# Attention by pairs of heads in a graph network kernel, with scores alternating between the array's halves

**Trace summary.** The page is one execution under the profiler, slowest core; times in us unless marked ns, Lnnn a source line. Parts: engine busy times, 40 slices in busy tenths (PEclk is TensorE's granted clock), DMA queues, the critical chain, the costliest instruction groups (busy, mean ns, idle before and its releaser), DMA issues.

```text
span 634.9 us, 9473 instructions
## 1 busy us (share of the span) xinstructions
PE 607.2 (96%) x3522; PEld 569.1 (90%) x3522; DVE 410.6 (65%) x790; ACT 272.3 (43%) x466; POOL 197.8 (31%) x203
## 2 busy tenths in 40 slices
PE   3899999999999989999999999999979999999996
PEld 2799999999998988888999999988869999988875
DVE  6899996767777657878887754432687333535255
ACT  4332235333353447787525555522355333524202
POOL 4148888864199954434101000000020000000004
PEclk9799999999999989999999999999989999999998
DMA  9996566699974691000265344444251444353002
GB/s 237 391 191 122 103 129 115 130 208 230 239 177 122 100 152 35 1 1 1 35 165 111 85 138 157 138 144 140 67 99 34 133 133 132 134 178 121 1 1 99
DMA packets 107931, 78.23 MB, mean 123 GB/s; under 512 B 46329, under 2 KB 101476, under 8 KB 107504
## 3 DMA queue, kind: packets, MB, share of 16 engines
q1 hardware_dynamic: 95872, 62.21, 36.8%
q0 software_dynamic: 11808, 15.42, 13.4%
q10 hardware_dynamic: 208, 0.03, 0.0%
HBM read 70.68 MB, written 6.96 MB: 122 GB/s over the span
## 4 chain that ended last, share of the span: by engine, by line
PE 88%; DVE 7%; ACT 3%; DMA 1%; issue 1%; SPq 0%; DVEq 0%; ACTq 0%
PE ps L1135 27%; PE ps L1137 26%; PE ps L1136 26%; PE ps L1240 3%; PE ps L1329 1%; DVE stats L771 1%; DMA x_sb<-in_x_dram 1%; DVE x_sb L1057 1%; DVE a_lo L811 1%; PE ps L1172 1%; PE ps L1399 1%; DVE b_lo L1048 1%; DVE ps L758 1%; PE ps L1344 0%; ACT ring_hi L499 0%
## 5 line engine op out<-in xcount | busy, mean ns | idle before, releaser
L1135 PE MATMUL ps<-a_hi,ring_hi 128*128 128x384 f32 (+1 forms) x352 | 120.2, 341 | 0.5 <-ACT idx L569 0.5
L1136 PE MATMUL ps<-a_hi,ring_lo 128*128 128x384 f32 (+1 forms) x352 | 118.9, 338 | 0.0
L1137 PE MATMUL ps<-a_lo,ring_hi 128*128 128x384 f32 (+1 forms) x352 | 118.7, 337 | 0.0
L765 DVE TENSOR_TENSOR ring_lo<-raw,ring_hi 128x1024 fp32r<-128x1024 f32 (+2 forms) x56 | 67.2, 1219 | 57.4 <-ACT ring_hi L494 57.3
L417 POOL DMA_INDIRECT cells<-rows,place x48 | 74.9, 1561 | 33.7 <-DVE rows L873 19.4
L494 ACT ACTIVATE ring_hi<-raw 128x1024 fp32r<-128x1024 f32 (+2 forms) x56 | 57.6, 1048 | 58.4 <-PE ps L1137 58.4
L767 DVE TENSOR_TENSOR ring_lo<-ps,ring_hi 128x1024 fp32r<-128x1024 f32 x56 | 67.4, 1203 | 4.8 <-ACT ring_hi L499 4.6
L758 DVE STREAM_TRANSPOSE ps<-raw 128x1024 f32<-128x1024 f32 x56 | 70.0, 1252 | 0.3
L1135 PEld LDWEIGHTS ps<-a_hi,ring_hi 128*128 128x128 f32 (+1 forms) x352 | 66.9, 190 | 0.9 <-ACT idx L569 0.6
L1136 PEld LDWEIGHTS ps<-a_hi,ring_lo 128*128 128x128 f32 (+1 forms) x352 | 67.0, 190 | 0.1
L1137 PEld LDWEIGHTS ps<-a_lo,ring_hi 128*128 128x128 f32 (+1 forms) x352 | 66.9, 190 | 0.1
(11 more groups left out here) (215 smaller groups left out, 1299.9 us busy)
## 6 DMA issues: line engine op xcount, KB each, us to landing
raw<-in_L_gnn_W_dram SPq DMA_DIRECT2D x22, 512.0 KB, 3.7
raw<-in_L_gnn_W_self_dram SPq DMA_DIRECT2D x16, 512.0 KB, 4.5
raw<-in_L_gnn_W_neigh_dram SPq DMA_DIRECT2D x16, 512.0 KB, 5.2
cells<-d_act POOLq DMA_DIRECT2D x3, 1729.5 KB, 10.1
raw<-in_L_gnn_wq_dram SPq DMA_DIRECT2D x32, 128.0 KB, 5.9
raw<-in_L_gnn_wiq_dram SPq DMA_DIRECT2D x32, 128.0 KB, 5.5
raw<-in_L_gnn_wk_dram SPq DMA_DIRECT2D x32, 128.0 KB, 2.7
raw<-in_L_gnn_wik_dram SPq DMA_DIRECT2D x32, 128.0 KB, 2.9
```

Of the source, the lines that this page charges most:

```text
L765: eng.tensor_tensor(d, r, as32(h), ALU.subtract).then_inc(w_lo, 1)
L1135: eng.matmul(out_, l[0], r[0], start=first, stop=False)
L1136: eng.matmul(out_, l[1], r[0], start=False, stop=False)
L1137: return eng.matmul(out_, l[0], r[1], start=False, stop=last)
```

**Timings so far.**

| what | value |
|---|---|
| median of 3 runs | 635.53 us |
| the profiled execution | 636.81 us |
| its span | 634.9 us |
| TensorE busy | 607.2 us, 96% of the span |
| VectorE, ScalarE, GpSimd busy | 410.6, 272.3, 197.8 us |
| attention on TensorE, from the third head's scores to the output projection | 241.60 to 309.87 us |

**Reference program.**

```python
q2 = (q @ wiq.T + biq).reshape(N, H, D).transpose(1, 0, 2)   # N = 384, H = 16, D = 64
k2 = (k @ wik.T + bik).reshape(N, H, D).transpose(1, 0, 2)
v2 = (v @ wiv.T + biv).reshape(N, H, D).transpose(1, 0, 2)
mask = _build_mask(edge_index, edge_type, edge_type_weights, x.dtype)
scores = jnp.einsum('hnd,hmd->hnm', q2, k2) * scale + mask[None]
attn = jax.nn.softmax(scores, axis=-1)
out = jnp.einsum('hnm,hmd->hnd', attn, v2)
out = out.transpose(1, 0, 2).reshape(N, OUT_F)
return out @ wo.T + bo
```

**Patch.** Two heads form a pair. Their six score products of one node tile are issued in one block, alternating between partitions 0 to 63 and 64 to 127, into two PSUM banks of their own, and the blocks have two sets of banks. One reciprocal serves a pair. Both heads' outputs use one PSUM bank; VectorE copies each, with its bias, to SBUF, and GpSimd splits the pair into high and low. The order of work on TensorE, VectorE, ScalarE and GpSimd is a new one, by pairs, with the exponentials of a pair's third tile a slot after those of the other two. Four probability buffers take the place of three.

```diff
-    AHEAD = 3
+    AHEAD = 4
...
GpSimd
-            for h in range(H):
+            def scale_probs(h):
                 for t in range(NT):
-                    eng.wait_ge(rinv_ready, h + 1)
+                    eng.wait_ge(rinv_ready, h // 2 + 1)
                     eng.tensor_scalar(prob(h, t), prob(h, t), stat(rinv, h, t), 1.0, ALU.mult,
                                       ALU.mult).then_inc(p_ready, 1)
+            def split_heads(g):
+                eng.wait_ge(o_even, g + 1)
+                eng.wait_ge(o_odd, g + 1)
+                eng.tensor_copy(q2[0][:, g, :], heads_out[g % 2]).then_inc(o_hi, 1)
+                eng.wait_ge(o_hi, g + 1)
+                eng.tensor_tensor(q2[1][:, g, :], heads_out[g % 2], as32(q2[0][:, g, :]),
+                                  ALU.subtract).then_inc(o_lo, 1)
+            for g in range(H // 2):
+                if g >= 2:
+                    split_heads(g - 2)
+                scale_probs(2 * g)
+                scale_probs(2 * g + 1)
+            split_heads(H // 2 - 2)
+            split_heads(H // 2 - 1)
...
ScalarE
-                    for h in range(H):
-                        if h:
-                            heads_hi(h - 1, (h - 1) // 2, (h - 1) % 2)
-                        if h + 1 < H:
-                            probs_hi(h + 1, (h + 1) % 2)
-                        if h + AHEAD < H:
-                            exps(h + AHEAD)
-                    heads_hi(H - 1, (H - 1) // 2, (H - 1) % 2)
+                    for t in range(NT - 1):
+                        exp_of(1, t, 0)
+                        exp_of(1, t, 1)
+                    probs_hi(0, 0)
+                    for g in range(H // 2):
+                        probs_hi(2 * g + 1, 1)
+                        if g + 1 < H // 2:
+                            exp_of(g + 1, 2, 0)
+                            exp_of(g + 1, 2, 1)
+                        if g + 2 < H // 2:
+                            exp_of(g + 2, 0, 0)
+                            exp_of(g + 2, 0, 1)
+                        if g + 1 < H // 2:
+                            probs_hi(2 * g + 2, 0)
+                        if g + 2 < H // 2:
+                            exp_of(g + 2, 1, 0)
+                            exp_of(g + 2, 1, 1)
...
VectorE
+            def row_sums(g):
+                eng.wait_ge(exp_done, 2 * NT * (g + 1))
+                c = 2 * g % AHEAD * NT
+                eng.reciprocal(rinv[:, c:c + 2 * NT], rs[:, c:c + 2 * NT]).then_inc(rinv_ready, 1)
...
+            def head_out(g, p, out_sem):
+                r = slice(D * p, D * p + D)
+                eng.wait_ge(pv_up, 2 * g + p + 1)
+                if g >= 2:
+                    eng.wait_ge(o_lo, g - 1)
+                b = ROWS["iv"] + g
+                eng.tensor_scalar(heads_out[g % 2][r, :], ps[r, 7, 0:N], bias[r, b:b + 1], None,
+                                  ALU.add).then_inc(out_sem, 1)
...
+                    mask_block(1, 0)
+                    row_sums(0)
+                    mask_block(1, 1)
+                    mask_block(1, 2)
                     probs_lo(0, 0)
+                    for g in range(H // 2):
+                        if g:
+                            head_out(g - 1, 1, o_odd)
+                        probs_lo(2 * g + 1, 1)
+                        if g + 2 < H // 2:
+                            mask_block(g + 2, 0)
+                        head_out(g, 0, o_even)
+                        if g + 1 < H // 2:
+                            row_sums(g + 1)
+                        if g + 2 < H // 2:
+                            mask_block(g + 2, 1)
+                            mask_block(g + 2, 2)
+                        if g + 1 < H // 2:
+                            probs_lo(2 * g + 2, 0)
+                    head_out(H // 2 - 1, 1, o_odd)
...
TensorE
-            def scores(h):
-                r = slice(D * (h % 2), D * (h % 2) + D)
-                for t in range(NT):
-                    if h >= 1:
-                        eng.wait_ge(sc_read, (h - 1) * NT + t + 1)
-                    mm3(ps[:, t, 0:N], [q[r, h // 2, t * P:(t + 1) * P] for q in q2], [k[r, h // 2, :] for k in k2],
-                        True, True).then_inc(sc_up, 1)
+            def score_block(g, t):
+                n = NT * g + t
+                bank = 2 * (n % 2)
+                if n >= 2:
+                    eng.wait_ge(sc_read, 2 * (n - 1))
+                for j, (a, b) in enumerate(((0, 0), (1, 0), (0, 1))):
+                    for p in range(2):
+                        r = slice(D * p, D * p + D)
+                        mm = eng.matmul(ps[:, bank + p, 0:N], q2[a][r, g, t * P:(t + 1) * P], k2[b][r, g, :],
+                                        start=j == 0, stop=j == 2)
+                        if j == 2:
+                            mm.then_inc(sc_up, 1)
...
-                    for h in range(H):
-                        if h + AHEAD < H:
-                            scores(h + AHEAD)
-                        if h + 1 < H:
-                            turn_probs(h + 1)
-                        attend(h, h % 2)
+                    for g in range(H // 2):
+                        turn_probs(2 * g + 1)
+                        if g + 2 < H // 2:
+                            score_block(g + 2, 0)
+                        attend(2 * g, 0)
+                        if g + 2 < H // 2:
+                            score_block(g + 2, 1)
+                            score_block(g + 2, 2)
+                        if g + 1 < H // 2:
+                            turn_probs(2 * g + 2)
+                        attend(2 * g + 1, 1)
```

More of the change, by code:

```diff
@@ L121, in gnn_stack @@
         stage = wedge[0:G, :, :].rearrange("p t n -> p (t n)")
-        prob_tiles = [tmp[:, j * NT * N:(j + 1) * NT * N] for j in range(2)] + [prob_own[:, :]]
+        prob_tiles = [tmp[:, j * NT * N:(j + 1) * NT * N] for j in range(2)] + [prob_own[:, :],
+                                                                                      cells_own[:, 0:NT * N]]
+        heads_out = [tmp[:, 2 * NT * N + j * N:2 * NT * N + (j + 1) * N] for j in range(2)]
         code = [wedge[:, 2, P + j * G:P + (j + 1) * G] for j in range(2)]
@@ L262, in gnn_stack @@
         pv_up = sem("pv_up")
+        o_even = sem("o_even")
+        o_odd = sem("o_odd")
         o_hi = sem("o_hi")
@@ L608, in v_out_hi, with exp_of @@
                 eng.activation(v_n[0][:, t, i * PAIR:(i + 1) * PAIR], pair_out(i, t), ACT.Copy).then_inc(v_hi, 1)
-            def exps(h):
-                for t in range(NT):
-                    eng.wait_ge(sc_read, h * NT + t + 1)
-                    eng.activation(prob(h, t), prob(h, t), ACT.Exp, bias=stat(nmx, h, t), scale=-1.0,
-                                   accum_out=stat(rs, h, t)).then_inc(exp_done, 1)
+            def exp_of(g, t, p):
+                h = 2 * g + p
+                eng.wait_ge(sc_read, 2 * NT * g + 2 * t + p + 1)
+                eng.activation(prob(h, t), prob(h, t), ACT.Exp, bias=stat(nmx, h, t), scale=-1.0,
+                               accum_out=stat(rs, h, t)).then_inc(exp_done, 1)
             def probs_hi(h, par):
@@ L618, in probs_hi @@
                     eng.wait_ge(pt_up, h * NT + j + 1)
[L619 to L626, removed]
+                    eng.activation(b_t[0][:, par * NT + j, :], ps[:, 4 + j, 0:N], ACT.Copy).then_inc(pt_hi, 1)
             for L in range(len(TURNED)):
                 if L == 6:
-                    for h in range(H):
-                        if h:
-                            heads_hi(h - 1, (h - 1) // 2, (h - 1) % 2)
-                        if h + 1 < H:
-                            probs_hi(h + 1, (h + 1) % 2)
-                        if h + AHEAD < H:
-                            exps(h + AHEAD)
-                    heads_hi(H - 1, (H - 1) // 2, (H - 1) % 2)
+                    for t in range(NT - 1):
[15 more added lines that the diff above has]
+                            exp_of(g + 2, 1, 1)
                 if L == 2:
@@ L670, in _ @@
                                 if i == PAIRS - 1:
-                                    if t == NT - 1:
-                                        probs_hi(0, 0)
-                                    exps(t)
+                                    exp_of(0, t, 0)
+                                    exp_of(0, t, 1)
             def relu_tile(n, o, u, dst, rows=P):
@@ L893, in turned_out, with mask_block @@
                                          ALU.subtract).then_inc(acc_free, 1)
[L895 to L898, removed]
+            def mask_block(g, t):
+                bank = 2 * ((NT * g + t) % 2)
+                for p in range(2):
+                    h = 2 * g + p
+                    eng.wait_ge(sc_up, 2 * NT * g + 2 * t + p + 1)
+                    eng.tensor_tensor_reduce(prob(h, t), ps[:, bank + p, 0:N], mask[:, t, :], -SCALE, -FAR, ALU.add, ALU.min,
                                              stat(nmx, h, t)).then_inc(sc_read, 1)
-            def row_sums(h):
```

(58 more changed lines are left out.)

**Outcome.** The edit hardly moved the run time (+0.24%).

The changed kernel takes 638.12 us (median of 22 runs, 636.39 to 640.32); the kernel before, on the same chip, takes 635.92 us (22 runs, 634.02 to 638.02). The ratio is 1.0024 with a 95% interval of 1.0013 to 1.0035: slower by about a quarter of a per cent, small but clear of the noise.

A forecast was written before the change was run, and what follows sets the result against it. TensorE was taken to bound the attention; a new chain of 8.68 us a pair against 8.96 saves 2 us over seven pairs, the start saves 2 and loses 3.5, net some 0.5 less: 635.0 us, range 629 to 640.5.

The forecast's parts named there:

- TensorE sets the end before the change: Attention stage: TensorE busy for all of each 8 us stretch at full clock, 4.48 us a head, 8.96 a pair.
- The array's halves overlap, up to twofold: Score matmuls: with full overlap a pair's scores fall from 3.52 to 1.76 us, and TensorE alone needs 7.20 a pair.
- The new chain (output, reciprocal, scalings, turning) holds a pair at 8.68 us: Steady pairs: 2.86 us from attending the even head through output, reciprocal, scalings and hand-offs, then TensorE work; 8.68 in all.
- The saving comes in each of some seven pairs, 2 us in all: Attention pairs: 0.28 us saved in each of some seven pairs, 2 us in all.
- At the start 2 us are saved and 3.5 lost: Attention start: first two heads' scores about 2 us less; turning head 0 waits, an estimated 3.5 us of idle TensorE.
- Net some 0.5 us less: Whole kernel: the saving over the pairs and the start together leave some 0.5 us less.
- ScalarE's work taken away is off the path: Attention stage: the ScalarE work that the change removes is off the path.
- The strongest way to slower: Score blocks: halves don't overlap, a pair takes 9.26 us, the kernel ends near 640; slower by over 0.5% given 0.23.

**Why the prediction was wrong.**

The forecast was 635.0 us, a hair faster than before; measured were 638.12 us, 2.2 us slower than the 635.92 before. The main cause is the end of the attention. Behind head 12 no scores are left, so nothing covers the wait for the last pair's probabilities: from there to the output projection the change takes 13.51 us where the kernel before took 8.90, 4.61 us more, and heads 0 to 12 give back only some 2 us.

That they give back no more was forecast: the new order of work puts the reciprocals of the next pair behind a masking and the output of the even head on VectorE, and scaling and turning the next even head wait for them. Moving only the reciprocals ahead of both brought the kernel from 638.12 to 631.15 us and a pair from 8.65 to 7.50, but the end only from 13.51 to 13.00.

- *TensorE sets the end before the change.* Right. It was full, and with the reciprocals moved it was full again at 7.50 us a pair, near the 7.20 that was counted for TensorE alone with the halves overlapping fully.
- *The array's halves overlap, up to twofold.* Right in the main. A block of six score matmuls took 0.73 us, and two blocks 1.32 with the reciprocals moved, where one half would take 1.17 and 2.35 by the 1.76 us for nine before. That alternation is needed for it, as the change assumed, was wrong: with three matmuls of one head and then three of the other a block took 0.73 as well.
- *The new chain (output, reciprocal, scalings, turning) holds a pair at 8.68 us.* Right: 8.66 in the trace, and the sums were ready 1.24 us before the reciprocal started. That it fits so closely is partly luck: from the end of attending to the transposes that the third scaling releases it took 2.61 us instead of 2.86 (256.32 to 258.93), turning the odd head 1.07 instead of 0.95, a score block 0.73 instead of 0.59.
- *The saving comes in each of some seven pairs, 2 us in all.* This step failed. It held for heads 0 to 12, which took 2.04 us less for the same work. The last pair was counted as one more that saves 0.28 us, and it cost 4.61. There the sums that the reciprocal needs come from ScalarE only at 298.88 us, when TensorE is done with attending head 12, and no score block covers the scalings that follow. With the whole chain pulled ahead (exponentials earlier, reciprocals first, scaling before the split) this part took 9.31 us, 4.20 less, of which 0.59 only moved ahead of head 12. The reciprocals alone gave 0.51 of it; that most of the rest is owed to the earlier exponentials follows from the order of work and wasn't tried alone. The sum should have been worked through pair by pair to the end, and not multiplied.
- *Not in the sum: the clock and the bank.* Of the 4.61 us, about 1.6 are no wait at all. TensorE stood idle for 1.98 us, its granted clock fell to 0.50, and attending a head took 2.94 us. With 15 idle-filling transposes there the clock stayed at 1.00, attending took 1.66, and the kernel 636.51 us instead of 638.12. Another 0.70 us is head 15's wait for the one PSUM bank that both heads' outputs share.
- *At the start 2 us are saved and 3.5 lost.* Too dark. Net 1.5 us lost were forecast; 0.07 were measured for the same work. The 3.5 us of idle TensorE had no row behind them; between the first scores and attending head 0 it was idle for 1.54.
- *Net some 0.5 us less.* For the same work the three parts make +0.07, -2.04 and +4.61: 2.64 us more.
- *ScalarE's work taken away is off the path.* It wasn't tried alone. No wait of TensorE in the attention of the kernel after ends on ScalarE directly, but behind head 12 the wait runs through GpSimd and the reciprocal back to ScalarE's sums, so ScalarE's order is on the path there.
- *The strongest way to slower was the lack of overlap, near 640 us.* Wrong reason. The overlap is there; the time was lost in the end of the attention. The range reached up to 640.5 for the sake of this rival, so that it holds the measured time is luck.

**What to carry to other kernels.**

When a reorganisation shortens the work of the engine that sets the end, follow one period through every engine's fixed order and see what each instruction stands behind, not only what it needs: here a reciprocal of 0.17 us that was ready to run stood behind a masking and an output and cost 1.15 us a pair. Then do the same for the last period, where the work that covered a wait has run out. A small move in another engine's order can be worth more than the change itself: it took 6.97 us off, where the change had added 2.2. A move too far ahead only shifts the wait: with the reciprocals put first in VectorE's turn, together with earlier exponentials and scalings, a pair took 8.34 us and not 7.50.

**What the runs showed of the hardware that was not expected.**

Two groups of matmuls on different halves of the array overlap without alternating in the program: three of one half and then three of the other took 0.73 us to the next work, as the alternating order did, though three in a single half start 0.17 apart and nine took 1.76. The Trainium skill (TensorE: Matmul & The Clock Gate, The mechanism) says that matmuls start and end in program order. The trace does not agree with that for the starts: the matmul that ends the first head's product is third in the program, but it starts 0.46 us into the block, 0.01 us from the one that ends the second head's, and so behind the second head's first two.

TensorE's clock fell to half behind one idle time of 1.58 us and two short ones of 0.17 and 0.23, and that cost about 1.6 us, nearly as much as the 1.98 us of idle time itself. In steady pairs with idle times of 0.33, 0.17 and 0.23 it stayed at 1.00. The length of one idle time doesn't settle it: with only the reciprocals moved the clock fell behind 1.05, 0.17 and 0.23 us, with the whole chain pulled ahead it stayed at 1.00 behind a single 1.38, and behind the 1.60 us ahead of the first scores it fell in four of the six traces and not in the other two.
